# Selective scan: B and C put on all partitions by DMA through DRAM instead of by matmuls, and another order of the projections

## The diff under test

Three things:

- The columns of the x projection's weight are put in another order on the host, so that the four rows of a group (two of B, two of C) stand together. ScalarE copies the 32 rows out of PSUM, one DMA writes them (64 KB) to DRAM, and eight DMAs of 1 MB, one for each group g, read them back, each with the same 8 KB of DRAM for all 128 partitions. The matmuls L813, the copies L538 and L652 and the split in two parts (L644) are gone.
- The output projection of a chunk begins in its own groups 58 to 63 with channel tiles 0 to 5 of two row tiles; the rest stands in groups 3 to 12 of the next chunk (before: all in groups 2 to 17).
- z, transposes, input projection and x projection get other slots; the input projection is spread over 21 groups (32 to 52) instead of 16 (37 to 52), the x projection over four instead of two. The residual is loaded earlier in the order of the SyncE queue.

```diff
-        OUT0, Z0, TR, IN0, XP, DT0, BC0 = 2, 18, 34, 37, 55, 58, 59
-        DT_AT, READ, SOFT_AT, ADD_AT = 2, 2, 5, 5
-        STATS, RSTD, NORM = 25, 26, 28
-        OUT_READ = [OUT0 + 4 * t + 6 for t in range(TT)]
-        Z_COPY = [Z0 + 2 * e + 4 for e in range(CT)]
-        TAP = [IN0 + 2 * e + 4 for e in range(CT)]
+        BACK_EARLY = {58 + n: (n // 3, n % 3) for n in range(6)}
+        BACK_LATE = {3: (0, 3), 4: (1, 3)} | {5 + n: (2 + n // 4, n % 4) for n in range(8)}
+        Z_AT = {13 + n: divmod(n, 2) for n in range(2 * CT)}
+        TR = 29
+        IN_AT = {32 + n + n // 3: divmod(n, 2) for n in range(2 * CT)}
+        XP_AT = {54 + n: n for n in range(4)}
+        DT0 = 59
+        DT_AT, READ, SOFT_AT, ADD_AT = 2, 2, 5, 4
+        STATS, RSTD, NORM = 22, 23, 26
+        OUT_READ = [6, 7, 11, 15]
+        Z_COPY = [14 + 2 * e + 3 for e in range(CT)]
+        TAP = [i + 3 for i, (e, half) in IN_AT.items() if half]
...
-        bc_parts = r.sb("bc_parts", [2 * BC_ROWS, CH], F32R)
-        bc = r.sb("bc", [P, BC_ROWS, CH])
+        bc_rows = r.sb("bc_rows", [BC_ROWS, CH])
+        bc = r.sb("bc", [P, NG, 2 * G, CH])
...
+            def spread_bc(it):
+
+                wait_freed(sp, "xp", it, 0)
+                for g in range(NG):
+                    if it:
+                        sp.wait_ge(bc_in[g], it * 16)
+                sp.dma_start(bc_dram.rearrange("(r t) -> r t", t=CH), bc_rows[:, :]).then_inc(s["bc_written"], 16)
+                sp.wait_ge(s["bc_written"], (it + 1) * 16)
+                for g in range(NG):
+                    if it:
+                        sp.wait_ge(s["hc_done"], (it - 1) * CG + CG - NG + g + 1)
+                    sp.dma_start(bc[:, g, :, :].rearrange("p r t -> p (r t)"),
+                                 row_on_all(bc_dram[g * 2 * G * CH:(g + 1) * 2 * G * CH])).then_inc(bc_in[g], 16)
...
                     if ct == 0:
-                        for j in range(G):
-                            wait_freed(pool, "bc", it, 4 * g + G + j)
+                        pool.wait_ge(bc_in[g], (it + 1) * 16)
...
-                nc.scalar.activation(bc_parts[0:BC_ROWS, :], bank[RANK:RANK + BC_ROWS, :], ACT.Copy).then_inc(s["xp_a_done"], 1)
+                nc.scalar.activation(bc_rows[:, :], bank[RANK:RANK + BC_ROWS, :], ACT.Copy).then_inc(freed("xp", it, 0), 1)
...
-            def spread_bc(it, g):
-                q = 4 * g + 3
-                bank = wait_full(dve, "bc", it, q)
-                if it:
-                    dve.wait_ge(s["hc_done"], (it - 1) * CG + CG - NG + g + 1)
-                nc.vector.tensor_copy(bc[:, row_of(q), :], bank[:, :]).then_inc(freed("bc", it, q), 1)
...
-            def spread_bc(it, g, half):
-                if g == 0 and half == 0:
-                    pe.wait_ge(s["xp_a_done"], 2 * it + 2)
-                    wait_freed(pe, "xp", it, 0)
-                for j in range(2):
-                    q = 4 * g + 2 * half + j
-                    bank = begin("bc", it, q)
-                    n = row_of(q)
-                    nc.tensor.matmul(bank[:, :], pick[:, n:n + 1].to_broadcast([2 * BC_ROWS, P]), bc_parts[:, :],
-                                     start=True, stop=True).then_inc(s["work_full"], 1)
...
-                    pe.wait_ge(s["gated"], (it + 1) * CT)
+                pe.wait_ge(s["gated"], it * CT + 2 * part + 2)
...
+                    if i in BACK_EARLY:
+                        project_back(it, *BACK_EARLY[i])
+            for t, part in BACK_LATE.values():
+                project_back(NCH - 1, t, part)
```

More of the change, by code:

```diff
@@ L224, in _, with stage_mamba @@
             nc.gpsimd.memset(keep["neg_half"][:, :], -0.5)
-def stage_mamba(nc, a, keep, out):
+def stage_mamba(nc, a, keep, bc_dram, out):
     with ExitStack() as ctx:
@@ L239, in stage_mamba @@
         TOTAL = NCH * CG
-        OUT0, Z0, TR, IN0, XP, DT0, BC0 = 2, 18, 34, 37, 55, 58, 59
-        DT_AT, READ, SOFT_AT, ADD_AT = 2, 2, 5, 5
-        STATS, RSTD, NORM = 25, 26, 28
-        OUT_READ = [OUT0 + 4 * t + 6 for t in range(TT)]
-        Z_COPY = [Z0 + 2 * e + 4 for e in range(CT)]
-        Z_SILU = {Z_COPY[2] + 1: (0, 1, 2), Z_COPY[5] + 1: (3, 4, 5), Z_COPY[7] + 1: (6, 7)}
-        TAP = [IN0 + 2 * e + 4 for e in range(CT)]
+        BACK_EARLY = {58 + n: (n // 3, n % 3) for n in range(6)}
[9 more added lines that the diff above has]
+        Z_COPY = [14 + 2 * e + 3 for e in range(CT)]
+        Z_SILU = {22: (0, 1, 2), 28: (3, 4, 5), 38: (6, 7)}
+        TAP = [i + 3 for i, (e, half) in IN_AT.items() if half]
         U_SILU = {TAP[2] + 3: (0, 1, 2), TAP[5] + 3: (3, 4, 5), TAP[7] + 3: (6, 7)}
-        GATE = {29: 0, 31: 1, 33: 2, 36: 3, 44: 4, 52: 5, 60: 6}
+        GATE = {24: 0, 25: 1, 28: 2, 35: 3, 43: 4, 51: 5, 59: 6}
         GATE_LAST = 2
@@ L261, in stage_mamba @@
         a_neg = r.sb("a_neg", [P, CT, N])
-        pick = r.sb("pick", [2 * BC_ROWS, BC_ROWS], F32R)
         x_in = r.sb("x_in", [P, TT, D])
@@ L291, in stage_mamba @@
                  "drive_done exp_done scan_done state_saved hc_done sum_done y_read gated z_done tap_done tap_added u_done "
-                 "xp_a_done out_gated residual_in stored own_act own_norm setup_done zero_done")
+                 "xp_read bc_written out_gated residual_in stored own_act own_norm setup_done zero_done")
         s = {n: r.sem(n) for n in names.split()}
@@ L295, in stage_mamba @@
         w_in = [r.sem(f"w_in{i}") for i in range(2)]
+        bc_in = [r.sem(f"bc_in{g}") for g in range(NG)]
         block = ctx.enter_context(nc.Block())
@@ L301, in before_scan @@
         def before_scan(n):
-            return ([("tr", n, k) for k in range(KD)] + [("in", n, e) for e in range(CT)] + [("xp", n, 0)]
-                    + [("bc", n, q) for q in range(BC_ROWS)])
+            return [("tr", n, k) for k in range(KD)] + [("in", n, e) for e in range(CT)] + [("xp", n, 0)]
         order, weights = before_scan(0), [("in", 0), ("z", 0)]
         for it in range(NCH):
-            order += [("out", it - 1, t) for t in range(TT)] if it else []
             order += [("z", it, e) for e in range(CT)]
             order += before_scan(it + 1) if it + 1 < NCH else []
+            order += [("out", it, t) for t in range(TT)]
             weights += ([("in", it + 1)] if it + 1 < NCH else []) + [("out", it)] + ([("z", it + 1)] if it + 1 < NCH else [])
-        order += [("out", NCH - 1, t) for t in range(TT)]
         seq = {use: n for n, use in enumerate(order)}
@@ L319, in w_view @@
             return w[:, :].rearrange("p (k n) -> p k n", k=CT if kind == "out" else KD)
-        def row_of(q):
-            g, j = divmod(q, 4)
-            return G * g + j if j < G else N + G * g + j - G
         def wait_full(engine, kind, it, n):
@@ L359, in load_residual @@
                     wait_full(sp, "tr", it + 1, KD - 1)
+                else:
+                    sp.wait_ge(s["stored"], it * TT * 16)
                 sp.dma_start(x_in[:, :, :], rows(it)).then_inc(s["residual_in"], 16)
@@ L368, in _ @@
             load_weights("z", 0)
+            spread_bc(0)
             for it in range(NCH):
+                more = it + 1 < NCH
                 if it:
-                    load_residual(it - 1)
                     for t in range(TT - 1):
@@ L375, in _ @@
                     wait_full(sp, "tr", 0, KD - 1)
-                if it + 1 < NCH:
+                if more:
                     load_weights("in", it + 1)
@@ L379, in _ @@
                     store(it - 1, TT - 1)
-                if it + 1 < NCH:
+                if more:
                     load_x(it + 1)
                 load_weights("out", it)
-                if it + 1 < NCH:
+                load_residual(it)
+                if more:
                     load_weights("z", it + 1)
-            sp.wait_ge(s["stored"], (NCH - 1) * TT * 16)
-            load_residual(NCH - 1)
+                    spread_bc(it + 1)
             for t in range(TT):
@@ L436, in _ @@
                     nc.gpsimd.tensor_tensor(hc[:, gs % HC_SLOTS, :, :], h[:, gs % H_SLOTS, :, :],
-                                            bc[:, N + g * G:N + (g + 1) * G, :], ALU.mult).then_inc(s["hc_done"], 1)
+                                            bc[:, g, G:2 * G, :], ALU.mult).then_inc(s["hc_done"], 1)
                     if it and i == GATE_LAST:
@@ L452, in _ @@
                                 add_tap(it + 1, e, 0)
-                        if i == DT0 + 3:
+                        if i == DT0 + 2:
                             add_soft(it + 1, 0)
@@ L464, in _ @@
             nc.scalar.activation(a_neg[:, :, :], a_neg[:, :, :], ACT.Copy, scale=-1.0).then_inc(s["setup_done"], 1)
[L466 to L469, removed]
+            act.wait_ge(s["setup_done"], 2)
             act.wait_ge(s["zero_done"], 1)
@@ L509, in split_x @@
                 bank = wait_full(act, "xp", it, 0)
-                nc.scalar.activation(dt_r[:, :], bank[0:RANK, :], ACT.Copy).then_inc(s["xp_a_done"], 1)
```

(82 more changed lines are left out.)

## What the kernel has to compute

```python
xz = einsum('bsd,ed->bse', xn, in_proj_w); x_in, z = split(xz, 2)
u = silu(causal_conv4(x_in) + conv_b)
dt_r, B, C = split(u @ x_proj_w.T, [64, 80])        # 64, 16 and 16 columns
dt = softplus(dt_r @ dt_proj_w.T + dt_proj_b)
A = -exp(A_log)
h = h * exp(dt[:, :, None] * A) + (dt * u)[:, :, None] * B[:, None, :]   # for each t
y = einsum('bdn,bn->bd', h, C)                                           # for each t
out = x + gate * (((y + u * D) * silu(z)) @ out_proj_w.T)
```

## Where the time went without the edit

| | before |
|---|---|
| median of 3 runs (lowest to highest), us | 6408.5 (6407.29 to 6408.95) |
| profiled execution, its own time, us | 6413.47 |
| its span, us | 6411.8 |
| mean granted TensorE clock | 0.937 |
| PE (matmul) busy, us | 5640.6 (88%) |
| DVE (VectorE) busy, us | 4219.5 (66%) |
| ACT (ScalarE) busy, us | 3001.2 (47%) |
| POOL (GpSimd) busy, us | 2937.7 (46%) |
| moved by DMA, MB | 278.21 |
| groups of the scan, first and last start of L672, us | 152.1 to 2479.0 |

### Profiler output for the unedited kernel

One profiled execution on the slowest core, in us unless ns is written; L12 is line 12 of the kernel. 1 busy time (PEld: TensorE's weight loads), 2 busy tenths in 40 slices (PEclk: granted clock), 3 DMA queues, 4 the chain that ended last, 5 costly groups with the idle time before them and its releaser, 6 DMA issues. The chain is left out here.

```text
span 6411.8 us, 62929 instructions
## 1 busy us (share of the span) xinstructions
PE 5640.6 (88%) x20320; PEld 2625.2 (41%) x20320; DVE 4219.5 (66%) x5481; ACT 3001.2 (47%) x5602; POOL 2937.7 (46%) x1520
## 2 busy tenths in 40 slices
PE   6788888888888786998999999999997898979798
PEld 2233333333333332443444444444443344454545
DVE  1989898888888895225777777777762444535354
ACT  3566665747575752331656565565653121212121
POOL 2676676758575753111666666666662000000000
PEclk7989898989999998997999999999998999989899
DMA  2001010100000002322101111111102201020101
GB/s 98 14 20 40 23 36 28 49 29 33 27 33 27 33 27 94 110 106 63 31 21 31 31 31 29 23 31 31 31 11 94 102 15 63 23 93 23 54 31 46
DMA packets 106065, 278.21 MB, mean 43 GB/s; under 512 B 11104, under 2 KB 12352, under 8 KB 99584
## 3 DMA queue, kind: packets, MB, share of 16 engines
q1 hardware_dynamic: 85792, 218.44, 10.9%
q0 software_dynamic: 9216, 33.56, 1.4%
q10 hardware_dynamic: 10784, 22.89, 1.0%
HBM read 207.19 MB, written 67.14 MB: 43 GB/s over the span
## 5 line engine op out<-in xcount | busy, mean ns | idle before, releaser
L436 POOL TENSOR_TENSOR mamba_hc<-mamba_h,mamba_bc 128x1024 f32<-128x1024 f32 x512 | 1213.7, 2371 | 768.5 <-DVE mamba_h L682 550.7
L1396 DVE TENSOR_REDUCE attn_mx<-attn_ps_max 128x1 f32<-128x512 f32 x2048 | 1269.7, 682 | 437.1 <-PE attn_ps_max L1268 432.5
L1251 POOL TENSOR_TENSOR attn_pair_sum<-attn_prob 128x1024 f32<-128x1024 f32 x512 | 1209.8, 2386 | 666.9 <-ACT attn_prob L1362 666.9
L1362 ACT ACTIVATE attn_prob<-attn_ps_s 128x512 f32<-128x512 f32 x2048 | 1061.1, 603 | 621.3 <-PE attn_ps_s L1293 617.8
L835 PE MATMUL mamba_y<-mamba_hc,ident 128*128 128x512 f32 x2048 | 1095.2, 663 | 271.3 <-POOL mamba_hc L436 269.8
L548 ACT ACTIVATE mamba_da<-mamba_dt,mamba_a_neg 128x512 f32<-128x512 f32 x1024 | 703.2, 689 | 815.0 <-DVE mamba_h L682 792.7
L682 DVE TENSOR_TENSOR_SCAN mamba_h<-mamba_da,mamba_state,mamba_h 128x512 f32<-128x512 f32 x768 | 939.4, 1264 | 0.0
L1293 PE MATMUL attn_ps_s<-attn_q_stack,attn_k_stack 100*128 100x512 f32 x2048 | 861.3, 424 | 9.0 <-ACT attn_prob L1362 4.1
L1268 PE MATMUL attn_ps_max<-attn_k_stack,attn_q_stack 98*128 98x512 f32 x2048 | 835.2, 415 | 17.2 <-DMA attn_q_stack<-qk_parts 16.3
L835 PEld LDWEIGHTS mamba_y<-mamba_hc,ident 128*128 128x128 f32 x2048 | 394.4, 207 | 876.4 <-POOL mamba_hc L436 464.6
L672 DVE TENSOR_TENSOR mamba_h<-mamba_du,mamba_bc 128x1024 f32<-128x1024 f32 x512 | 619.4, 1210 | 107.1 <-ACT mamba_state L554 87.0
(11 more groups left out here) (229 smaller groups left out, 6439.7 us busy)
## 6 DMA issues: line engine op xcount, KB each, us to landing
mamba_w<-in_in_proj_w_T SPq DMA_DIRECT2D x16, 2048.0 KB, 7.9
qk_parts<-qkv_pair POOLq DMA_DIRECT2D x64, 512.0 KB
attn_k_stack<-qk_parts SPq DMA_DIRECT2D x96, 256.0 KB
attn_q_stack<-qk_parts SPq DMA_DIRECT2D x96, 256.0 KB
mamba_x_in<-in_x SPq DMA_DIRECT2D x16, 1024.0 KB, 9.9
mamba_w<-in_out_proj_w_T SPq DMA_DIRECT2D x8, 2048.0 KB, 8.8
lin_norm_x<-x_after_L SPq DMA_DIRECT2D x16, 1024.0 KB, 5.6
lin_x_res<-x_after_L SPq DMA_DIRECT2D x16, 1024.0 KB, 5.5
```

The lines of the kernel that those rows point to most:

```text
L436: nc.gpsimd.tensor_tensor(hc[:, gs % HC_SLOTS, :, :], h[:, gs % H_SLOTS, :, :], bc[:, N + g * G:N + (g + 1) * G, :], ALU.mult).then_inc(s[ ...
L1251: nc.gpsimd.tensor_tensor(pair_sum[p % 2][:, at], prob[2 * p % SLOTS][:, at], prob[(2 * p + 1) % SLOTS][:, at], ALU.add).then_inc(s["sum_d ...
L1362: nc.scalar.activation(prob[kt % SLOTS][:, c * CH:(c + 1) * CH], ps_s[n % BANKS][:, :], ACT.Exp).then_inc(s["exp_done"], 1)
L1396: nc.vector.tensor_reduce(mx[hd % 3][:, qt, kc:kc + 1], ps_max[seq % BANKS][:, :], AX.X, ALU.max).then_inc(s["bank_read"], 1)
```

## A guess before measuring

VectorE bounds the scan inside chunks, but at chunk ends waits for spreading matmuls. Gains of 152, 17, 12 and 15 us less 25 make 171; less 10 for late transfers, 161: 6247 us, range 6185 to 6330.

## Timing with the edit

Faster: a run takes 4.0% less time than it did.

The changed kernel takes 6152.7 us (median of 4 runs, 6151.8 to 6157.4) against 6407.9 us for the kernel before on the same chip: a ratio of 0.9603, 95% interval 0.9587 to 0.9620. It is 255 us faster.

The account below looks back on a forecast made before the run.

Parts of the forecast that it names:

- the mechanism at the chunk's end: Around a chunk's end VectorE waits for matmuls spreading B and C, then copies them: 174 us, about 22 us a chunk.
- The prediction's step: Removing spreading waits and copies frees up to 152 us at seven chunk ends, and 17 us before the first group.
- The missing term: Scan, VectorE around dt*u: the prediction named no wait for dt and no long dt*u, and gave them no size.
- The deduction that was not due: Chunk ends: 25 us taken off, as TensorE with early output projection needs 4.1 us a group against VectorE's 3.7.
- The wrong sign: Scan: taps spread over more groups should take 15 of the 87.0 us that VectorE waits for saved states.
- The small terms: 17 us gained before the first group, about 12 us at the end, and 10 us kept for late transfers.
- The rival: Chunk starts: reads of one DRAM row at a third of the rate, some 45 us waits, near 6590 us; slower 0.08.

## Looking back

### Why the prediction was wrong

The prediction was 6247 us, range 6185 to 6330, and 161 us of gain; 6152.7 us and 255 us were measured. The direction held, and so did the mechanism at the chunk's end, where VectorE waited for rows of B and C. The sum was 94 us short. The step that failed is a term put at nothing: the time that VectorE loses around dt*u. Besides, one deduction was not due, and one term had the wrong sign.

**The main cause of the outcome** is that B and C reach all partitions by DMA. VectorE had waited 108.3 us in the scan for matmuls that spread them over two PSUM banks, and had spent 38.7 us on copies. With the transfers alone and all projections in their old slots, the kernel took 6241.5 us in place of 6408.4: 166.9 of the 255 us. The prediction's step was 152 us at seven chunk ends and 17 us ahead of the first group, 169 us together. Waits and copies for 151.8 us did go in the scan, and 23.2 us ahead of it, but that the kernel's gain came so close to 169 is in part luck: dt*u became 30 us longer, and a wait of 17.3 us for the output projection went, neither of which was foreseen.

**The missing term.** dt*u is the multiplication that VectorE makes once per channel tile from dt, and GpSimd makes the addition that finishes dt. The prediction left out that the change puts this addition one group earlier, and that the new slots of the projections also bring dt earlier. In the kernel before, VectorE waited 41.2 us for dt, and its 64 multiplications dt*u took 116.4 us, between 671 and 2832 ns for the same shape. With the transfers in and the old slots, moving only that addition brought 6241.5 down to 6152.6 us, 88.9 us, which is the time of the whole change. In the kernel before it brought 67.8 us. In the changed kernel the gain has two sources: with the addition put back there the kernel took 6185.2 us, 32.5 us more, and the other 56.3 us came with the new slots. Which of the slots does it was not tried. From the kernel before to the changed one, VectorE's wait for dt fell from 41.2 to 1.5 us and its dt*u from 116.4 to 87.4 us, 68.7 us together. That is less than 88.9 because the transfers without earlier dt had first made dt*u 30 us longer. The price could be read ahead of the result: a row of identical multiplications with a mean of 1.82 us and a least of 0.67 is one that something holds up.

What holds it up is seen in the kernel before around 277 us (start, duration, engine, line; GpSimd, then VectorE):

```profile
276.09 1.26 POOL L412 TENSOR_TENSOR mamba_dt<-mamba_dt,mamba_soft 128x512 f32<-128x512 f32 x1
277.31 2.34 POOL L436 TENSOR_TENSOR mamba_hc<-mamba_h,mamba_bc 128x1024 f32<-128x1024 f32 x1
```

```profile
277.38 2.82 DVE L664 TENSOR_TENSOR mamba_du<-mamba_dt,mamba_u 128x512 f32<-128x512 f32 x1 [0.53 <-POOL mamba_dt L412]
280.24 1.22 DVE L672 TENSOR_TENSOR mamba_h<-mamba_du,mamba_bc 128x1024 f32<-128x1024 f32 x1
```

GpSimd finishes dt and starts its next product at 277.31. VectorE, released by the same addition, starts dt*u 0.07 us later and ends at 280.20, which is 0.55 us after GpSimd's product ends at 279.65. A late dt thus costs the lateness, and then the whole of GpSimd's next product. When, with the transfers in the old slots, GpSimd was made to wait for dt*u, the median of dt*u fell from 2824 to 701 ns and the kernel gained 70.0 us. The Trainium skill, "SBUF — State Buffer", section "Who interferes with whom", says that a VectorE instruction with two inputs in SBUF contends with a GpSimd instruction that reads SBUF, and that the second to issue waits for the first to end. The trace agrees: dt and u lie in SBUF, and the 2.82 us are the 2.27 us left of GpSimd's product and 0.55 us of work. It holds for other starts too: in the changed kernel a dt*u that began 1.10 us into a product of 2.35 us took 1.80 us (417.67 us), which is the 1.25 us left of it and again 0.55. The multiplication by B, with only one of its inputs in SBUF and the other in PSUM, never took over 1226 ns in 512 instances. Not all of the hold is gone: in the changed kernel 41 of the 64 dt*u still took over 1 us, among them the first of each of seven chunks with 2.83 us. At 0.67 us each the 64 would need 43 us in place of 88, so that some 45 us are left, an estimate from these durations.

**The deduction that was not due.** The prediction took off 25 us because TensorE would need 4.1 us a group at the chunk's end against VectorE's 3.7. TensorE was full there in the changed kernel, and VectorE did not wait for it (columns: the stretch, its length, busy us and instructions of PE, PEld, DVE, ACT, POOL, then clock, DMA share, GB/s):

```profile
370.00:376.00 6.00, 6.00 (x15) 2.55 (x14) 5.93 (x6) 4.42 (x10) 3.98 (x2) 1.00 0.02 6
376.00:382.00 6.00, 6.00 (x14) 2.22 (x13) 6.00 (x6) 3.37 (x6) 4.93 (x4) 1.00 0.77 277
382.00:388.00 6.00, 6.00 (x15) 2.66 (x14) 5.75 (x5) 3.46 (x8) 5.23 (x3) 1.00 0.99 416
388.00:394.00 6.00, 4.14 (x11) 1.63 (x10) 6.00 (x6) 1.76 (x4) 2.35 (x1) 1.00 1.03 430
```

VectorE is busy for 23.68 of these 24 us, one held dt*u of 2.83 us among them. Two reasons can be read. The first is TensorE's pace (start, duration, line):

```profile
373.46 1.88 PE L794 MATMUL mamba_y<-mamba_hc,ident 128*128 128x512 f32 x4
375.17 1.88 PE L782 MATMUL mamba_work<-mamba_w,mamba_zy 128*128 128x512 f32 x4
376.89 1.88 PE L794 MATMUL mamba_y<-mamba_hc,ident 128*128 128x512 f32 x4
```

The sums and the projection of a group take 376.89 - 373.46 = 3.43 us here, while VectorE's groups follow each other every 3.48 us. The granted clock is 1.00. It was 0.70 from 430 to 470 us in the kernel before, where TensorE made short bursts for two banks and waited for their copies; with both levels (2.4 and 1.2 GHz) in that stretch, a group's four matmul records took between 1.98 and 3.78 us. The prediction's 2.1 us a group for the sums is their mean over both levels, 1095.2 us for 512 groups. Second, only six groups carry the early projection, and three buffers lie between GpSimd and TensorE; that these took up the lag is argued, not shown.

**The wrong sign.** The spreading of the taps (ScalarE's part of the convolution) over 21 groups in place of 16 was to save 15 us of VectorE's wait for the saved state. That wait rose from 87.0 to 103.0 us. With the transfers in the old slots it was 87.1 us, and 93.7 us with the early addition as well, so the new slots as a whole added some 9 us. Which of them did was not tried.

**The small terms.** For late transfers 10 us were kept; VectorE waited 1.9 us for them. Ahead of the first group 23.8 us were gained where 17 were foreseen. At the end 12 us were foreseen from six early parts of the last projection; 9.1 us came. The wait of 17.3 us for the output projection in the scan went too, but not by its early start: it was gone with the transfers in the old slots. Beside the early addition the new order as a whole brought nothing: the old order with the transfers and the early addition took 6152.6 us, the new one 6152.7.

**The rival.** That 128 reads of one DRAM row would run at a third of the rate of other loads did not come about. The eight transfers of a chunk, 8 MB, were issued from 376.6 us on and moved at up to 430 GB/s in the rows above. "DMA: Bandwidth & Descriptors" in the Trainium skill, section "Specifications", puts the ceiling of the SBUF ports at 435 GB/s, and by that the fullest 6 us of these transfers ran at the ceiling.

### What to carry to other kernels

A value that every partition needs can go through DRAM and come back by a DMA with a partition step of zero: 8 MB a chunk cost the bounding engine 1.9 us of waits in the whole scan, where two PSUM banks and four copies a group had cost it 152 us. When a diff moves one small instruction between engines that wait for each other, price the wait that it ends and the stretch of work that follows that wait. Compare the mean of a row with the least duration of one instance: where they differ by a factor of two or more at one shape, as they did here, look for a neighbour that holds the engine up. Making that neighbour wait can be a gain.

### What the runs showed of the hardware that was not expected

- A VectorE multiplication of two SBUF tiles, 0.67 us alone, takes 2.82 us when it starts just after a GpSimd product of 2.34 us has started; one wait added on GpSimd made the kernel with the transfers alone 70.0 us faster. In the groups and the busy shares the 2.82 us count as busy.
- One 8 KB piece of DRAM read by 128 partitions comes at up to 430 GB/s (DMA share 1.03), while VectorE stays busy for 6.00 of 6.00 us.
- Where the short spreading matmuls went, the granted clock rose. Over the first channel tile of the second chunk it was 0.71 in the kernel before (420 to 468 us), 0.94 with the transfers alone in the old slots (395 to 426 us), and 1.00 in the changed kernel (385 to 415 us).
